# Turning the inputs of a new batch in four pieces of one PSUM bank instead of two of two banks, and reading the first batch's inputs in two halves

## The chip, the cores and the metric

The kernel runs on one core of a Trainium2 chip. The metric is the device time of one execution in microseconds (us); the time before is the median of three runs. The engines are TensorE (PE, with its weight loads as PEld), VectorE (DVE), ScalarE (ACT), GpSimd (POOL) and SyncE (SP), whose queue issues most of the DMAs.

## The reference

One transformer layer over `query` of shape (4, 1024, 256) in float32: causal attention with 16 heads of 128, a layer norm, a mixture of 8 experts (two per token) with a shared expert, and another layer norm.

```python
q = (query @ w_q + b_q).reshape(B_, T_, NUM_HEADS, HEAD_SIZE)
k = (query @ w_k + b_k).reshape(B_, T_, NUM_HEADS, HEAD_SIZE)
v = (query @ w_v + b_v).reshape(B_, T_, NUM_HEADS, HEAD_SIZE)
logits = jnp.einsum('bthd,bThd->bhtT', q, k) * jax.lax.rsqrt(jnp.float32(HEAD_SIZE))
logits = logits - 10000000000.0 * (1.0 - mask)          # mask: i >= j
weights = jax.nn.softmax(logits, axis=-1)
attn = jnp.einsum('bhtT,bThd->bthd', weights, v).reshape(B_, T_, NUM_HEADS * HEAD_SIZE)
x = _layernorm(x + attn @ w_o + b_o)
x = _layernorm(x + ffn(x))                              # routed and shared experts
```

## The kernel before

**Tiling.** Attention is done batch by batch (4 batches), and within a batch by pairs of heads (8 pairs), which makes 32 pairs in a row. Every float32 operand of a product is split in two float32r parts, `high` (written by ACT) and `low` (what is left, written by DVE), and each product is made of three matmuls: this is `three()` at L724. The inputs of one batch, turned so that the 256 features lie on the partitions, are `xT[high]` and `xT[low]`, each 128 partitions x 2 feature chunks `c` x 1024 tokens. All q, k and v projections of a batch read them.

**One pair** is the list of steps in `TENSOR_ORDER`, in the order in which PE does them: `s` a row block of scores (PE L798), `t` a turn of probabilities (PE L808), `p` probabilities times v (PE L727 into `unitP`), `q`, `k`, `v`, `o` the projections (PE L727 into `banks`), `a` and `b` being the halves of 512 tokens. The list is written so that a pair's projections for the next pair (`q2a`, `k2a`, `q2b`, `k2b`) stand among its own scores and products. The `place` of a step is its index in the list.

**Order on ACT and DVE.** `engine_order` (L188) sorts the same steps for ACT and DVE by place plus a lag from `SCALAR_LAG` or `VECTOR_LAG`: ACT copies a projection 2 places after PE made it, does the exponential of a score row 4 places after, and so on. Each engine then works strictly through its list, and waits on semaphores where an input isn't there.

**PSUM.** Scores and projections share four banks of 512 columns (`banks`), given out by `attention_schedule` to the step whose banks were used longest ago. A step waits until what last lay in its bank has been read (`free`: `exp_done`, `proj_low_done`, `output_added` or `xt_low_done`).

**The new batch.** In the last pair of a batch (`LAST_STEPS`) the inputs of the next batch are turned. They lie in `x_stage` (1 MB, loaded by `load_x` at L624 long before). Two steps of kind `x` stand directly ahead of `q2a`: step `c` turns 8 blocks of 128x128 into two banks (PE L750), ACT copies 1024 columns to `xT_high` (L856), DVE subtracts to `xT_low` (L921). `q2a` is the first step that reads the new `xT`; it waits for both `xT_low` (`xt_low_done`). This happens three times, near 453, 932 and 1410 us. In `engine_order` the `x` steps are a part of their own: nothing of the other steps passes them on ACT or DVE.

**The start.** A first block loads, on SP's queue, `x_stage`, the first q and k weights and the three biases; PE turns the biases, ACT copies them. Then all engines meet, and a second block begins in which PE does the `BEFORE` steps: the two `x` steps and the four projections `q0a k0a q0b k0b` of the first pair. POOL splits the weights (`wqk`) meanwhile.

Of the kernel before, what the change touches and what calls it, by code (L numbers as in the profile page):

```python
# [24 lines left out]
F32 = mybir.dt.float32  # L25
# [3 lines left out]
ACT = mybir.ActivationFunctionType  # L29
# [29 lines left out]
SCALAR_LAG = {"norm": 0, "keep": 0, "row": 2.0, "softmax": 0, "x": 0, "q": 2.0, "k": 2.0, "v": 2.0, "score": 4.0, "turn": 1.5, "unit_end": 0.5}  # L59
VECTOR_LAG = {"stats": 0, "moments": 0, "row": 3.0, "logit": 2.0, "shift": 0, "pick": 0, "rank": 2.0, "slots": 0, "x": 0, "q": 3.0, "k": 3.0, "v": 3.0, "o": 2.0, "score": 1.0, "inverse": 5.0, "turn": 2.5, "unit_end": 1.5}  # L60
# [14 lines left out]
def attention_schedule(refresh=False, first=False, route=0):  # L75
# [54 lines left out]
    if refresh:  # L130
        at = next(k for k, s in enumerate(steps) if s["kind"] == "q" and s["head"] == 2)
        steps[at:at] = [dict(kind="x", c=c, bank=2 * c, banks=2, frees=("xt_low_done", c + 1), place=at) for c in range(2)]
# [55 lines left out]
def engine_order(steps, lag):  # L188


    items, part = [], 0
    for k, s in enumerate(steps):
        part += (s["kind"] == "x") != (k > 0 and steps[k - 1]["kind"] == "x")
        kinds = [s["kind"]] + ["inverse"] * (s["kind"] == "score") + ["unit_end"] * (s["kind"] == "pv" and s["last"])
        items += [((part, s["place"] + lag[kind]), kind, s) for kind in kinds if kind in lag]
# [238 lines left out]
def layer(nc, query, w_q, b_q, w_k, b_k, w_v, b_v, w_o, b_o, w_router, we_gate, we_up, we_down,  # L434
# [31 lines left out]
    BEFORE = [dict(s, free={}) for s in X_STEPS] + HEAD  # L466
# [11 lines left out]
    with ctx:  # L478
# [46 lines left out]
        xt_full = counted("xt_full", DC)  # L525
        xt_high = counted("xt_high", DC)
        xt_low_done = counted("xt_low_done", DC)
        x_staged = sem("x_staged")
# [40 lines left out]
        with ExitStack() as st:  # L569
# [54 lines left out]
            def load_x(sp, b):  # L624
                sp.dma_start(x_stage[:, :, 0:D], query[bass.ds(b, 1)].rearrange("o (t p) d -> p (o t) d", p=P)
                             ).then_inc(x_staged, 16)


            with nc.Block() as block:
                @block.sync  # L630
                def _(sp):

                    load_x(sp, 0)
                    load_qk(sp, 0, 0)
                    for m, bias in enumerate((b_q, b_k, b_v)):
                        sp.dma_start(bias_rows[m * H:(m + 1) * H, :], bias.rearrange("(h d) -> h d", d=HD)).then_inc(bias_in, 16)

# [31 lines left out]
            with nc.Block() as block:  # L669
                @block.sync  # L670
                def _(sp):
# [38 lines left out]
                    sp.wait_ge(xt_full, at("xt_full", 0, DC))  # L710
                    load_x(sp, 1)
                    with sp.Fori(0, B - 2) as b:
                        rest_of_batch(b)
                        wait_alone(sp, passed, xt_full, at("xt_full", b + 1, DC))
# [1140 lines left out]
```

## Time and profile before

| | us |
|---|---|
| median of 3 runs (2261.46 to 2262.87) | 2262.32 |
| the profiled execution, its time | 2262.44 |
| its span | 2260.7 |
| PE busy | 2160.3 (96%) |
| DVE busy | 1635.7 (72%) |
| ACT busy | 1277.5 (57%) |
| POOL busy | 856.0 (38%) |
| mean granted TensorE clock | 0.984 |

The span goes from the first to the last instruction; 1.7 us lie outside it. Times in the trace are counted from the span's start. A busy share is a mean over stages: what a stall costs is read at the place where it is. PE's granted clock is given as a share of 2.4 GHz.

### The profile page before, as it was taken

Reading aid. Unit: us, or ns where it says so; the run is one execution under the profiler, and the core shown is the slowest. Engines: PE = TensorE matmul, PEld = TensorE weight load, DVE = VectorE, ACT = ScalarE, POOL = GpSimd, SP = SyncE. Lnnn points to the kernel's source line nnn. Section 1 sums busy time; section 2 is a strip of 40 time slices with the busy share of each in tenths; the row PEclk is TensorE's granted clock in tenths of the full one; section 3 lists DMA queues with packets and bytes.
Section 4 is the critical chain, followed back from the end, with each engine's and each line's share of the span. In section 5 each row is a group of like instructions: output and inputs, shape, how many; then the busy total and the mean of one; then the engine's idle time right before and its main releaser. Section 6 shows DMA issues by size and latency. Waiting matters only on the chain. (4 is left out here: it accounts for less than half of the span.)

```text
span 2260.7 us, 47341 instructions
## 1 busy us (share of the span) xinstructions
PE 2160.3 (96%) x13613; PEld 1934.9 (86%) x13613; DVE 1635.7 (72%) x4579; ACT 1277.5 (57%) x2771; POOL 856.0 (38%) x1030
## 2 busy tenths in 40 slices
PE   7999999999999999999999999999999999869996
PEld 6899999988888999898888998888899998659985
DVE  5777777778777777777777777787777776655557
ACT  4555555555645555556555556556555555526654
POOL 3333333324326333234245333343363332354454
PEclk9999999999999999999999999999999999789998
DMA  3001000010001100100002000100010000233453
GB/s 102 19 19 37 19 19 19 19 34 20 20 15 40 57 19 19 34 25 20 12 23 72 19 19 19 38 16 20 20 58 19 19 14 5 73 99 123 123 185 105
DMA packets 96532, 92.43 MB, mean 41 GB/s; under 512 B 7528, under 2 KB 87928, under 8 KB 96344
## 3 DMA queue, kind: packets, MB, share of 16 engines
q1 hardware_dynamic: 89864, 72.40, 10.8%
q0 software_dynamic: 6480, 17.77, 2.1%
q8 instruction: 89, 1.46, 0.3%
q14 instruction: 99, 0.81, 0.1%
HBM read 66.07 MB, written 24.07 MB: 40 GB/s over the span
## 5 line engine op out<-in xcount | busy, mean ns | idle before, releaser
L1033 POOL TENSOR_SCALAR probs<-probs,inverse 128x128 f32<-128x128 f32 (+7 forms) x512 | 381.9, 748 | 793.7 <-DVE inverse L957 793.1
L874 ACT ACTIVATE probs<-banks,shift 128x128 f32<-128x128 f32 (+7 forms) x512 | 379.2, 741 | 266.9 <-DVE shift L951 262.5
L880 ACT ACTIVATE probsT_high<-turnP 128x512 fp32r<-128x512 f32 (+2 forms) x640 | 322.8, 531 | 180.9 <-PE turnP L808 173.7
L961 DVE TENSOR_TENSOR probsT_low<-turnP,probsT_high 128x512 fp32r<-128x512 f32 (+2 forms) x640 | 375.4, 604 | 21.1 <-ACT probsT_high L880 15.5
L808 PE MATMUL turnP<-ident,probs 128*128 128x128 f32 x2304 | 339.3, 272 | 0.3 <-issue 0.3
L948 DVE TENSOR_REDUCE row_max<-banks 128x1 f32<-128x128 f32 (+6 forms) x448 | 307.4, 686 | 0.0
L808 PEld LDWEIGHTS turnP<-ident,probs 128*128 128x128 f32 x2304 | 276.0, 140 | 31.0 <-issue 0.5
L727 PE MATMUL unitP<-probsT_high,v_low 128*128 128x512 f32 (+2 forms) x640 | 252.7, 395 | 12.0 <-DVE probsT_low L961 11.4
L798 PE MATMUL banks<-kT_high,qT_high 128*128 128x512 f32 (+2 forms) x768 | 235.6, 361 | 11.1 <-DVE qT_low L927 3.8
L727 PE MATMUL unitP<-probsT_low,v_high 128*128 128x512 f32 (+2 forms) x640 | 230.5, 360 | 0.0
L727 PE MATMUL unitP<-probsT_high,v_high 128*128 128x512 f32 (+2 forms) x640 | 230.1, 360 | 0.0
L727 PE MATMUL banks<-xT_high,wqk_low 128*128 128x512 f32 x520 | 213.3, 410 | 10.8 <-DVE xT_low L921 10.2
L798 PE MATMUL banks<-kT_high,qT_low 128*128 128x512 f32 (+2 forms) x768 | 221.4, 342 | 0.0
L798 PE MATMUL banks<-kT_low,qT_high 128*128 128x512 f32 (+2 forms) x768 | 221.1, 342 | 0.0
L945 DVE CUSTOM_DVE_ANT_0 banks<-banks,maskneg 128x128 f32<-128x128 f32 x512 | 151.2, 295 | 82.5 <-PE banks L798 71.1
L727 PE MATMUL banks<-xT_low,wqk_high 128*128 128x512 f32 x520 | 206.9, 398 | 0.0
L727 PE MATMUL banks<-xT_high,wqk_high 128*128 128x512 f32 x520 | 206.8, 398 | 0.0
L927 DVE SCALAR_TENSOR_TENSOR qT_low<-banks,bias_cols,qT_high 128x512 fp32r<-128x512 f32 x130 | 97.6, 751 | 121.5 <-ACT qT_high L860 120.8
L860 ACT ACTIVATE qT_high<-banks,bias_cols 128x512 fp32r<-128x512 f32 x130 | 89.5, 689 | 135.7 <-PE banks L727 134.6
L927 DVE SCALAR_TENSOR_TENSOR kT_low<-banks,bias_cols,kT_high 128x512 fp32r<-128x512 f32 x130 | 97.6, 751 | 79.8 <-ACT kT_high L860 79.8
L798 PEld LDWEIGHTS banks<-kT_low,qT_high 128*128 128x128 f32 x768 | 135.3, 188 | 19.2
L727 PE MATMUL banks<-wo_high,headT_low 128*128 128x256 f32 x512 | 149.9, 293 | 0.6 <-ACT probs L874 0.6
(263 smaller groups left out, 5240.2 us busy)
## 6 DMA issues: line engine op xcount, KB each, us to landing
x_stage<-x_disp SPq DMA_DIRECT2D x71, 129.0 KB
raw_wqk<-in_L_attn_w_q SPq DMA_DIRECT2D x66, 128.0 KB, 2.2
raw_wqk<-in_L_attn_w_k SPq DMA_DIRECT2D x66, 128.0 KB, 2.3
raw_wv<-in_L_attn_w_v SPq DMA_DIRECT2D x33, 256.0 KB, 2.9
raw_wo<-in_L_attn_w_o SPq DMA_DIRECT2D x32, 256.0 KB, 2.6
w_routed<-y_rows SPq DMA_DIRECT2D x8, 1024.0 KB, 13.7
x_stage<-in_L_attn_query SPq DMA_DIRECT2D x4, 1024.0 KB, 5.5
stream<-in_L_attn_query SPq DMA_DIRECT2D x4, 1024.0 KB, 5.6
```

The source lines that it names most:

```text
L727: made = pe.matmul(dst, a[x][ra], b[y][rb], start=first and j == 0, stop=last and j == 2)
L798: made = pe.matmul(slot[:, at0 + lo:at0 + hi], qT[h][x][:, qi * P:(qi + 1) * P], kT[h][y][:, lo:hi], start=j == 0, stop=j == 2)
L808: made = pe.transpose(turned_block(s)[0][:, (i - first) * P:(i - first + 1) * P], probs[g][:, i, kb * P:(kb + 1) * P], ident[:])
L860: act.activation(dst[:, s["part"] * BANK:(s["part"] + 1) * BANK], slot, ACT.Identity, bias=bias_cols[:, "qk".index(kind), head_at(n, s["he ...
L874: act.activation(probs[quad][:, i, 0:keys], slot[:, at0:at0 + keys], ACT.Exp, bias=shift[:, row:row + 1], scale=SCALE, accum_out=row_sum[: ...
L880: act.activation(high, source, ACT.Copy).then_inc(turn_high, 1)
L927: dve.scalar_tensor_tensor(low[:, r], slot, bias_cols[:, "qk".index(kind), head_at(n, s["head"])], high[:, r].bitcast(F32), ALU.add, ALU.s ...
L945: made = dve.tensor_tensor_reduce(diagonal, diagonal, maskneg[:], 1.0, -3e38, ALU.add, ALU.max, row_max[:, 0, row:row + 1])
L948: made = dve.reduce_max(row_max[:, 1, row:row + 1], slot[:, at0:at0 + qi * P], AX.X)
L961: dve.tensor_tensor(low, source, high.bitcast(F32), ALU.subtract).then_inc(turn_low_done, 1)
L1033: pool.tensor_scalar(r, r, inverse[:, row:row + 1], 1.0, ALU.mult, ALU.mult).then_inc(divided, 1)
```

## The change

Four things are changed.

1. In the last pair of a batch there are four `x` steps in place of two. Each turns four blocks (512 tokens, the half `half`, of feature chunk `c`) into one bank: pieces 1 and 2 are the first 512 tokens, pieces 3 and 4 the second. They are laid at places 49.5, 52.5, 56.5 and 57.5, in banks 0, 1, 2 and 1; `q2a` is place 56.
2. `engine_order` sorts `x` steps among all others, with lags of 1 (ACT) and 2 (DVE).
3. `q2a` waits for two of the four pieces, `q2b` (and `q0b` at the start) for all four.
4. `x_stage` is loaded in two halves, each with a semaphore. At the start the order on SP's queue becomes first half, biases, weights, second half.

```diff
-SCALAR_LAG = {..., "x": 0, ...}
+SCALAR_LAG = {..., "x": 1.0, ...}
-VECTOR_LAG = {..., "x": 0, ...}
+VECTOR_LAG = {..., "x": 2.0, ...}
...
     if refresh:
-        at = next(k for k, s in enumerate(steps) if s["kind"] == "q" and s["head"] == 2)
-        steps[at:at] = [dict(kind="x", c=c, bank=2 * c, banks=2, frees=("xt_low_done", c + 1), place=at) for c in range(2)]
+        for nth, (place, bank) in enumerate(((49.5, 0), (52.5, 1), (56.5, 2), (57.5, 1))):
+            at = next(k for k, s in enumerate(steps) if s["place"] > place)
+            steps.insert(at, dict(kind="x", nth=nth, half=nth // 2, c=nth % 2, bank=bank, banks=1, frees=("xt_low_done", nth + 1), place=place))
...
-    items, part = [], 0
-    for k, s in enumerate(steps):
-        part += (s["kind"] == "x") != (k > 0 and steps[k - 1]["kind"] == "x")
+    items = []
+    for s in steps:
...
-        items += [((part, s["place"] + lag[kind]), kind, s) for kind in kinds if kind in lag]
+        items += [(s["place"] + lag[kind], kind, s) for kind in kinds if kind in lag]
...
-    BEFORE = [dict(s, free={}) for s in X_STEPS] + HEAD
+    BEFORE = [dict(s, free={}, bank=s["nth"], place=s["nth"]) for s in X_STEPS] + HEAD
...
-            def load_x(sp, b):
-                sp.dma_start(x_stage[:, :, 0:D], query[bass.ds(b, 1)].rearrange("o (t p) d -> p (o t) d", p=P)
-                             ).then_inc(x_staged, 16)
+            def load_x(sp, b, half):
+                blocks = slice(half * TB // 2, (half + 1) * TB // 2)
+                sp.dma_start(x_stage[:, blocks, 0:D], query[bass.ds(b, 1)].rearrange("o (t p) d -> p (o t) d", p=P)[:, blocks, :]
+                             ).then_inc(x_staged[half], 16)
...
-                    load_x(sp, 0)
-                    load_qk(sp, 0, 0)
+                    load_x(sp, 0, 0)
                     for m, bias in enumerate((b_q, b_k, b_v)):
                         sp.dma_start(bias_rows[m * H:(m + 1) * H, :], bias.rearrange("(h d) -> h d", d=HD)).then_inc(bias_in, 16)
+                    load_qk(sp, 0, 0)
+                    load_x(sp, 0, 1)
...
                                 if s["c"] == 0:
-                                    pe.wait_ge(x_staged, batch * 16 + 16)
-                                for t in range(TB):
+                                    pe.wait_ge(x_staged[s["half"]], batch * 16 + 16)
+                                for t in range(TB // 2):
...
-                                    if batch is not None and h == 0:
-                                        pe.wait_ge(xt_low_done, at("xt_low_done", batch, DC))
+                                if batch is not None and h == 0 and kind == "q":
+                                    pe.wait_ge(xt_low_done, at("xt_low_done", batch, DC * (half + 1)))
```

How the instructions stand is shown at three places. First PE in the last pair of a batch, around `q2a`, before. `L798` are scores, `L808` turns of probabilities, `L750` the turns of the new inputs, `L727 ... xT_high,wqk_low` the projection `q2a`.

```order
1241 L798 MATMUL banks<-kT_high,qT_high 128x512 [waits output_added]
1242 L798 MATMUL banks<-kT_low,qT_high 128x512
1243 L798 MATMUL banks<-kT_high,qT_low 128x512
1244 L808 MATMUL turnP<-ident,probs 128x128 x11
1245 L736 REGISTER_ALU
1246 L748 ISA [waits exp_done]
1247 L750 MATMUL banks<-ident,x_stage 128x128 [waits x_staged]
1248 L750 MATMUL banks<-ident,x_stage 128x128 x7
1249 L736 REGISTER_ALU
1250 L750 MATMUL banks<-ident,x_stage 128x128 [waits exp_done]
1251 L750 MATMUL banks<-ident,x_stage 128x128 x7
```

The same stretch of PE now (four lines further down in the file: `L754` turns the inputs, `L812` the probabilities, `L731` is the projection).

```order
1250 L740 REGISTER_ALU
1251 L754 MATMUL banks<-ident,x_stage 128x128 [waits exp_done]
1252 L754 MATMUL banks<-ident,x_stage 128x128 x3
1253 L812 MATMUL turnP<-ident,probs 128x128 x11
1254 L740 ISA
1255 L761 REGISTER_ALU [waits xt_low_done]
1256 L763 REGISTER_ALU [waits wqk0_ready]
1257 L731 MATMUL banks<-xT_high,wqk_low 128x512 [waits xt_low_done]
```

Before, all 16 turns stood between the 11 turns of probabilities and `q2a`. Now the 11 turns of probabilities stand between piece 2 and `q2a`; piece 1 is two steps further up, pieces 3 and 4 behind `q2a`.

Second, ACT in the same stretch, before. `L874` are the exponentials of score rows, `L880` copies of turned probabilities, `L856` the copy of the turned inputs.

```order
358 L874 ACTIVATE probs,row_sum<-banks,shift 128x256 [waits shift_ready]
359 L872 REGISTER_ALU
360 L874 ACTIVATE probs,row_sum<-banks,shift 128x384 [waits shift_ready]
361 L879 REGISTER_ALU
362 L880 ACTIVATE probsT_high<-turnP 128x512 [waits turned]
363 L879 REGISTER_ALU
364 L880 ACTIVATE probsT_high<-turnP 128x512 [waits turned]
365 L872 REGISTER_ALU
366 L874 ACTIVATE probs,row_sum<-banks,shift 128x512 [waits shift_ready]
```

And ACT now (`L878` exponentials, `L884` copies of probabilities, `L860` inputs).

```order
357 L859 ISA
358 L860 ACTIVATE xT_high<-banks 128x512 [waits xt_full]
359 L876 REGISTER_ALU
360 L878 ACTIVATE probs,row_sum<-banks,shift 128x256 [waits shift_ready]
361 L859 REGISTER_ALU
362 L860 ACTIVATE xT_high<-banks 128x512 [waits xt_full]
363 L876 REGISTER_ALU
364 L878 ACTIVATE probs,row_sum<-banks,shift 128x384 [waits shift_ready]
```

Piece 1 stands ahead of the exponential of 256 columns, piece 2 ahead of that of 384; before, both copies came behind all four exponentials of the group.

Third, SP's queue at the start, before.

```order
1 L625 DMA x_stage<-in_L_attn_query 128x8x256
2 L616 DMA raw_wqk<-in_L_attn_w_q 128x2x128
3 L616 DMA raw_wqk<-in_L_attn_w_k 128x2x128
4 L636 DMA bias_rows<-in_L_attn_b_q 16x128
5 L636 DMA bias_rows<-in_L_attn_b_k 16x128
6 L636 DMA bias_rows<-in_L_attn_b_v 16x128
```

And now.

```order
1 L626 DMA x_stage<-in_L_attn_query 128x4x256
2 L636 DMA bias_rows<-in_L_attn_b_q 16x128
3 L636 DMA bias_rows<-in_L_attn_b_k 16x128
4 L636 DMA bias_rows<-in_L_attn_b_v 16x128
5 L616 DMA raw_wqk<-in_L_attn_w_q 128x2x128
6 L616 DMA raw_wqk<-in_L_attn_w_k 128x2x128
7 L626 DMA x_stage<-in_L_attn_query 128x4x256
```

The biases have moved from behind 1 MB of inputs and 256 KB of weights to behind 512 KB of inputs, and the second half of the inputs is last.

## Rows read from the trace of the kernel before

**Rows 1.** What PE waited for: total us, times, longest us.

```profile
PE unitP L727 <- DVE probsT_low L961: 11.4, 13, 2.0
PE banks L727 <- DVE xT_low L921: 10.2, 4, 2.6
```

**Rows 2.** Windows: length, busy us of PE, PEld, DVE, ACT, POOL; clock, DMA, GB/s.

```profile
300.00:400.00 100.00, 100.00 (x643) 90.58 (x642) 75.95 (x215) 58.75 (x128) 31.89 (x41) 1.00 0.06 18
900.00:1000.00 100.00, 97.20 (x622) 87.67 (x621) 73.81 (x205) 56.61 (x122) 31.02 (x39) 1.00 0.09 28
```

**Rows 3.** PE in order of time, third refresh: start, us, work, [idle before].

```profile
1407.14 0.33 PE L798 MATMUL banks<-kT_high,qT_high 128*128 128x384 f32 x1
1408.36 0.39 PE L798 MATMUL banks<-kT_high,qT_high 128*128 128x512 f32 x1
1409.06 1.36 PE L808 MATMUL turnP<-ident,probs 128*128 128x128 f32 x11
1410.26 1.04 PE L750 MATMUL banks<-ident,x_stage 128*128 128x128 f32 x8
1411.50 1.09 PE L750 MATMUL banks<-ident,x_stage 128*128 128x128 f32 x8 [0.20 <-ACT probs L874]
1415.18 0.50 PE L727 MATMUL banks<-xT_high,wqk_low 128*128 128x512 f32 x1 [2.59 <-DVE xT_low L921]
1417.35 0.39 PE L727 MATMUL unitP<-probsT_high,v_low 128*128 128x512 f32 x1
1418.29 0.54 PE L798 MATMUL banks<-kT_high,qT_high 128*128 128x384 f32 x2
```

**Rows 4.** ACT in order of time, third refresh.

```profile
1408.94 0.58 ACT L874 ACTIVATE probs<-banks,shift 128x384 f32<-128x384 f32 x1 [0.77 <-DVE shift L951]
1409.69 1.08 ACT L880 ACTIVATE probsT_high<-turnP 128x512 fp32r<-128x512 f32 x2
1411.69 1.96 ACT L856 ACTIVATE xT_high<-banks 128x1024 fp32r<-128x1024 f32 x2
```

**Rows 5.** DVE in order of time, third refresh.

```profile
1409.41 0.30 DVE L945 CUSTOM_DVE_ANT_0 banks<-banks,maskneg 128x128 f32<-128x128 f32 x1 [0.44 <-PE banks L798]
1410.41 1.27 DVE L961 TENSOR_TENSOR probsT_low<-turnP,probsT_high 128x512 fp32r<-128x512 f32 x2
1412.77 2.36 DVE L921 TENSOR_TENSOR xT_low<-banks,xT_high 128x1024 fp32r<-128x1024 f32 x2 [0.35 <-ACT xT_high L856]
```

**Rows 6.** First refresh: two PE instructions, the window behind; and a window elsewhere.

```profile
457.80 0.61 PE L727 MATMUL banks<-xT_high,wqk_low 128*128 128x512 f32 x1 [2.59 <-DVE xT_low L921]
461.55 0.39 PE L727 MATMUL unitP<-probsT_high,v_low 128*128 128x512 f32 x1
458.00:460.00 2.00, 2.00 (x6) 1.51 (x6) 0.00 (x0) 0.00 (x0) 0.00 (x0) 0.51 0.00 0
650.00:660.00 10.00, 7.98 (x32) 6.12 (x31) 7.00 (x20) 3.92 (x8) 5.48 (x7) 0.83 0.10 26
```

**Rows 7.** All engines in order of time, at the start.

```profile
3.41 0.42 SPq L636 DMA_DIRECT2D bias_rows<-in_L_attn_b_v  x1
7.76 0.34 PE L642 MATMUL turnP<-ident,bias_rows 48*128 48x48 f32 x1 [7.76 <-DMA bias_rows<-in_L_attn_b_v]
8.81 3.65 PE L750 MATMUL banks<-ident,x_stage 128*128 128x128 f32 x16 [0.70 <-PEq L629]
9.59 1.27 POOL L1024 TENSOR_TENSOR wqk_low<-raw_wqk,wqk_high 128x512 fp32r<-128x512 f32 x1
14.92 0.76 PE L727 MATMUL banks<-xT_high,wqk_low 128*128 128x512 f32 x1 [2.46 <-DVE xT_low L921]
17.61 0.45 PE L727 MATMUL banks<-xT_high,wqk_low 128*128 128x512 f32 x1
```

**Rows 8.** Windows at the start (last number: GB/s), and the inputs' time to landing.

```profile
0.00:4.00 4.00, 0.00 (x0) 0.00 (x0) 0.00 (x0) 1.28 (x1) 1.58 (x10) 1.00 0.46 123
6.50:7.00 0.50, 0.00 (x0) 0.00 (x0) 0.00 (x0) 0.00 (x0) 0.00 (x0) 1.00 0.09 22
x_stage<-in_L_attn_query SPq DMA_DIRECT2D x1, 1024.0 KB, 5.6
```

More of the change, by code:

```diff
@@ L56 @@
 TURN_BUFFERS = 3
-SCALAR_LAG = {"norm": 0, "keep": 0, "row": 2.0, "softmax": 0, "x": 0, "q": 2.0, "k": 2.0, "v": 2.0, "score": 4.0, "turn": 1.5, "unit_end": 0.5}
-VECTOR_LAG = {"stats": 0, "moments": 0, "row": 3.0, "logit": 2.0, "shift": 0, "pick": 0, "rank": 2.0, "slots": 0, "x": 0, "q": 3.0, "k": 3.0, "v": 3.0, "o": 2.0, "score": 1.0, "inverse": 5.0, "turn": 2.5, "unit_end": 1.5}
+SCALAR_LAG = {"norm": 0, "keep": 0, "row": 2.0, "softmax": 0, "x": 1.0, "q": 2.0, "k": 2.0, "v": 2.0, "score": 4.0, "turn": 1.5, "unit_end": 0.5}
+VECTOR_LAG = {"stats": 0, "moments": 0, "row": 3.0, "logit": 2.0, "shift": 0, "pick": 0, "rank": 2.0, "slots": 0, "x": 2.0, "q": 3.0, "k": 3.0, "v": 3.0, "o": 2.0, "score": 1.0, "inverse": 5.0, "turn": 2.5, "unit_end": 1.5}
 def first_column(s):
@@ L524, in layer @@
         raw_o = sem("raw_o")
[L525 to L528, printed above, removed]
+        xt_full = counted("xt_full", 2 * DC)
+        xt_high = counted("xt_high", 2 * DC)
+        xt_low_done = counted("xt_low_done", 2 * DC)
+        x_staged = [sem(f"x_staged{half}") for half in range(2)]
         consts_in = sem("consts_in")
@@ L709, in _ @@
                         loads(g, g, g + 1)
[L710 to L711 removed]
+                    sp.wait_ge(xt_full, at("xt_full", 0, 2 * DC))
+                    load_x(sp, 1, 0)
+                    load_x(sp, 1, 1)
                     with sp.Fori(0, B - 2) as b:
                         rest_of_batch(b)
[L714 removed]
+                        wait_alone(sp, passed, xt_full, at("xt_full", b + 1, 2 * DC))
                         wait_alone(sp, passed, rt.sems["a_sent"], (b + 1) * rt.per["a_sent"])
[L716 removed]
+                        load_x(sp, b + 2, 0)
+                        load_x(sp, b + 2, 1)
                     rest_of_batch(B - 2)
@@ L747, in run @@
                                 if s["c"] == 0:
-                                    pe.wait_ge(x_staged, batch * 16 + 16)
-                                for t in range(TB):
+                                    pe.wait_ge(x_staged[s["half"]], batch * 16 + 16)
+                                for t in range(TB // 2):
                                     made = pe.transpose(slot[:, t * P:(t + 1) * P],
-                                                        x_stage[:, t, s["c"] * P:(s["c"] + 1) * P], ident[:])
+                                                        x_stage[:, s["half"] * TB // 2 + t, s["c"] * P:(s["c"] + 1) * P], ident[:])
                                 made.then_inc(xt_full, 1)
@@ L854, in run @@
                             if kind == "x":
-                                act.wait_ge(xt_full, at("xt_full", batch, s["c"] + 1))
-                                act.activation(xT[0][:, s["c"], :], slot, ACT.Copy).then_inc(xt_high, 1)
+                                act.wait_ge(xt_full, at("xt_full", batch, s["nth"] + 1))
+                                act.activation(xT[0][:, s["c"], s["half"] * BANK:(s["half"] + 1) * BANK], slot, ACT.Copy).then_inc(xt_high, 1)
                             elif kind in "qk":
@@ L918, in run @@
                             if kind == "x":
-                                c = s["c"]
-                                dve.wait_ge(xt_high, at("xt_high", batch, c + 1))
-                                dve.tensor_tensor(xT[1][:, c, :], slot, xT[0][:, c, :].bitcast(F32),
+                                c, r = s["c"], slice(s["half"] * BANK, (s["half"] + 1) * BANK)
+                                dve.wait_ge(xt_high, at("xt_high", batch, s["nth"] + 1))
+                                dve.tensor_tensor(xT[1][:, c, r], slot, xT[0][:, c, r].bitcast(F32),
                                                   ALU.subtract).then_inc(xt_low_done, 1)
```

1 line of the change is left out of this document (removed).

## The prediction

> **What bounds the kernel now.** The page comes first: PE is busy 96% of the span, DVE 72%, ACT 57%. A mean says little, so the second view is the list of what PE waited for [rows 1]. Two entries are much larger than the rest. The first, 11.4 us in 13 waits for turned probabilities, has no part in the change. The second is 10.2 us in 4 waits, 2.6 us at the longest, in which a projection waited for `xT_low`. Those four are the start and the three places where a new batch is turned.
>
> The third view is windows of 100 us. In attention's ordinary pairs PE is busy 100.00 of 100 us, while DVE has 76 [rows 2]: PE is the bound there, the others have room, and what is taken off PE's path comes off the time. The window with a refresh in it has 97.20, so 2.80 us are missing, and they are all at the refresh. There the timeline shows how [rows 3]: PE does the 11 turns of probabilities, then 16 turns of inputs (with 0.20 idle between the two eights), and then stands 2.59 us until `q2a` starts at 1415.18. ACT meanwhile copies 2 x 1024 columns in 1.96 us from 1411.69 [rows 4], and DVE subtracts them in 2.36 us from 1412.77 to 1415.13 [rows 5]. It is a plain chain PE, ACT, DVE, PE with nothing beside it on PE. The attention stages are followed by the experts, which begin when the last pair is done, so a saving in any of them should reach the end.
>
> The start is the fourth view [rows 7]. Nothing runs until the biases are in (7.76), all engines then meet, the turns of the inputs begin at 8.81 and end at 12.46, and `q0a` starts at 14.92.
>
> **The refresh, step by step (three times).** One turn costs PE 0.109 us: 11 from 1409.06 to 1410.26 [rows 3]. There are 16 before and 16 after, 1.75 us of PE either way. What changes is what stands behind them.
>
> Take the times of the third refresh. Piece 1 is laid in front of the score at 1407.14 and costs 0.44, so the score of 1408.36 starts at 1408.80, and piece 2, where the turns of probabilities were (1409.06), runs from 1409.50 to 1409.94. The 11 turns follow, to 1411.14: then PE is ready for `q2a`. What `q2a` needs is the low part of pieces 1 and 2. Turned results are taken up 0.17 after the next could start (the eight of 1410.26 end at 1411.30, 1.04 later, where 8 x 0.109 is 0.87). So ACT has piece 2 at 1410.1 and copies 512 columns in 0.54 (half of 1.08 [rows 4]), until 1410.7. DVE is then still busy with the row maximum of the score of 512, which it began at 1409.41 before and left at 1410.41 [rows 5]; now it begins at 1409.95 (0.44 later for PE, and behind the subtraction of piece 1) and ends at 1410.95. The subtraction of 512 columns takes 0.64 (half of 1.27 [rows 5]), which gives 1411.6, and PE sees it 0.05 later. `q2a` starts at 1411.7 in place of 1415.18, after a wait of some 0.5.
>
> That is 3.5 us earlier. Pieces 3 and 4 now stand behind `q2a`, 8 x 0.109 = 0.9, so the next score, at 1418.29 before [rows 3], starts at 1415.7: **2.6 us for each refresh, 7.8 for three.** The ends: with no wait at `q2a` it would be 3.1 each. If `q2a` waited as long as the old stall, 2.6, it would be 0.5; the row nearest is the working just shown, and I take 2.6.
>
> What is late next. ACT now works strictly through a list in which piece 2 stands ahead of the exponential of 384 columns. That exponential started at 1408.94 [rows 4]; it will wait for PE's piece 2 and its copy, until 1410.7. It is 1.8 late. Two copies (1.08) and the exponential of 512 follow, done by 1413.3. The score that needs this bank comes at 1415.7, so 2.4 us of room. The closest is piece 4: turned by 1414.8, copied by 1415.5, subtracted behind `q2a`'s low part by 1416.4. The second of the two scores, 0.96 behind the first, needs its bank at 1416.6. Room 0.2. If that cover is gone, each 0.1 us more on DVE is 0.1 on PE. The extra instructions (two copies of 512 for each one of 1024) cost ACT 4 x 0.54 - 1.96 = 0.2 and DVE 4 x 0.64 - 2.36 = 0.2; both lie beside PE and are in the times above. POOL and SP keep their order; the transfers of a later batch are issued long before they are read, as two of 512 KB for one of 1 MB.
>
> **The clock behind the first refresh.** In the first refresh the stall was followed by a window with a granted clock of 0.51 [rows 6]: PE ran at 1.2 GHz. Nine matmuls of 512 columns took from 457.80 to 461.55, 3.75 us; the same nine took from 1415.18 to 1417.35, 2.17 us, in the third [rows 3]. With a wait of 0.5 instead of 2.6 and 0.2 I expect no fall. **1.6 us,** or nothing if a fall comes all the same.
> The Trainium skill (TensorE: Matmul & The Clock Gate, Part 1: The HAM clock gate) says that the window in which activity is counted runs freely, so that the point of the change differs from run to run. The trace agrees, since two equal stalls had no fall and one did. By that rule this 1.6 belongs to the profiled execution rather than to the change, and the sum would be 14.1 in place of 15.7.
>
> **The start.** The biases landed with the last data, 4.3 us after their issue at 3.41. By 4.00 the DMAs had moved 123 x 4 = 492 KB [rows 8], so the first half of `x_stage` (524 thousand bytes) will be through at 4.1. In the old order data ended at about 6.7 (22 GB/s from 6.5 on, [rows 8]) and the last bias counted as landed at 7.7, 1.0 later; so the biases land at about 5.2 and PE turns them at 5.25 in place of 7.76. The rest of the meeting takes as long as it did (7.76 to 8.81), and piece 1 starts at 6.3. Pieces 1 and 2 need 8 x 0.215 = 1.7 (16 took 3.65, end to end, with the last ending 0.2 late [rows 7]), to 8.0. The second half of the inputs is issued at 3.9; all 1.3 MB are still through at about 6.7 to 7.0, landed by 7.7, so pieces 3 and 4 follow at once, to 9.75. Weights: POOL's second half of the split ended at 10.86, 2.05 after the old 8.81, so 8.35 now. The low part of piece 2 is there at about 9.6. `q0a` starts at 9.75 in place of 14.92: **5.2 us.** The low end: if the second half alone takes the 5.6 us that 1 MB took to land [rows 8], it is there at 9.5, `q0a` starts at 11.2, and 3.7 are left.
> The Trainium skill (DMA: Bandwidth & Descriptors, Rules for kernel authors) asks for 1 MiB or more in a DMA for full bandwidth, which speaks against the halves. No row here shows halves; by the rule the start would come nearer to 3.7 than to 5.2, and the sum would be 14.2.
>
> In the old order `q0a` began with six matmuls at 1.2 GHz, 14.92 to 17.61 = 2.7 us, after a pause of 2.46; at 0.23 each (2.17 / 9, the 9 of the third refresh) they need 1.4 to 1.5. Now PE will have worked without a pause since 6.3 when `q0a` begins. Between 0 and 1.2 us more, and I take **1.0**. The first pair after that moves as a whole: its waits are for ACT, DVE and PE, which all move.
>
> **The sum.** 7.8 + 1.6 + 5.2 + 1.0 = 15.6. The profiled execution took 2262.44 (span 2260.7 and 1.7 outside), so 2246.8. It is within 0.12 us of the median 2262.32, so the same number stands for the median.
>
> **The rivals.**
> *Given back on DVE (20%).* The room of 0.2 at the second score is gone, and `q2a`'s wait is longer, because ACT stands for PE's pieces while exponentials queue up. For it: the 1.8 us by which an exponential is late. Against it: DVE has idle time of 0.44 there and 24% over all [rows 2, 5]. Price: some 1.5 us of each refresh. 15.6 - 4.5 = 11.1: 2251.3.
> *The start moves little (10%).* The biases land late whatever is in front of them, 4.3 after their issue is then a cost of its own (issued by 2.3, landed at 6.6), or the second half is late. 7.76 becomes 6.7, and `q0a` starts at 11.2 at best: 3.7 and none of the clock's 1.0. 15.6 - 2.5 = 13.1: 2249.3.
> *The clock moves elsewhere (12%).* PE's clock fell also at 650 us (0.83 over 10 us [rows 6], which is 1.7 us lost), where a later pair stalls. With everything earlier, a fall may come where none was, or stay at one refresh. 1.6 less: 2248.4; by the free-running windows of the skill's page cited above it could be either sign.
> *Slower (3%).* Place: ACT in the last pair. If each piece's copy holds up the row maxima, exponentials and POOL's divisions in turn, so that scores and products behind wait each for one more round (PE, DVE, ACT), PE loses what it won. Such a round is about 1.7. From three rounds in each refresh (5.1 against 2.6 + (1.6 + 6.2) / 3 = 5.2) the gain is gone; at four, 6.8, the kernel takes 2262.4 + 4.8 = 2267.2. Against it: the score that needs the late bank has 2.4 of room.
> *It does nothing that counts (3%).* The experts' stage ends at a time set by something else, such as a transfer; then within 0.2%, say 2260. No view shows such a thing.
>
> **How the numbers follow.** The forecast has the remaining 52%, with a range of its own from 2244.5 to 2248.4 or so. The best end is 3.1 x 3 + 1.6 + 5.2 + 1.2 = 17.3: 2245.1, and 1.7 more if a fall of the clock elsewhere goes: 2243.4. The worst that I take in is both the first and second rival, 8.6: 2253.8. The range is 2243.4 to 2254. A difference of 0.2% is 4.5 us, about what a measurement can tell: faster 0.93, same 0.05, slower 0.02.
>
> **What would show it.** In the profile after, each refresh should have PE waiting under 1 us at the first projection from the new `xT`, two blocks of 4 turns ahead of the 11 and two behind, the score pair following without a wait, and 100 us windows with a refresh at 99 or more. No window at half clock behind it. At the start PE's first instruction should come at 5.2, the first turn of inputs at 6.3, `q0a` near 9.8. It would be wrong if PE waits over 1.5 us for `xT_low` in a refresh, if new waits for exponentials appear at the scores, if the biases land after 6.5, or if PE's waits elsewhere grow by what was won.

## The result, and the profile after

The changed kernel takes 2245.17 us (median of 5 runs, 2243.40 to 2251.56) against 2262.87 (median of 5 runs, 2261.46 to 2270.33) of the kernel before, compared on one chip. The ratio of times is 0.9922, with a 95% interval of 0.9906 to 0.9939: 14 to 21 us less. In a second comparison, of 6 runs with 17 of before, the medians were 2248.17 and 2262.72, ratio 0.9933 (0.9920 to 0.9946). The profiled execution took 2247.89 us, with a span of 2246.1: 14.6 less than before.

**The refresh.** This is PE in order of time in the third refresh (start, us, work, idle before), and the rows answer to [rows 3]. `L754` turns inputs, `L812` probabilities, `L802` are scores, `L731` projections and products with v.

```profile
1394.44 0.60 PE L754 MATMUL banks<-ident,x_stage 128*128 128x128 f32 x4
1394.79 0.42 PE L802 MATMUL banks<-kT_high,qT_high 128*128 128x384 f32 x1
1396.11 0.39 PE L802 MATMUL banks<-kT_high,qT_high 128*128 128x512 f32 x1
1396.80 0.60 PE L754 MATMUL banks<-ident,x_stage 128*128 128x128 f32 x4
1397.24 1.36 PE L812 MATMUL turnP<-ident,probs 128*128 128x128 f32 x11
1398.89 0.50 PE L731 MATMUL banks<-xT_high,wqk_low 128*128 128x512 f32 x1 [0.29 <-DVE xT_low L925]
1400.40 0.60 PE L754 MATMUL banks<-ident,x_stage 128*128 128x128 f32 x4
1401.54 0.60 PE L754 MATMUL banks<-ident,x_stage 128*128 128x128 f32 x4
1402.92 0.54 PE L802 MATMUL banks<-kT_high,qT_high 128*128 128x384 f32 x2
1403.89 0.40 PE L802 MATMUL banks<-kT_high,qT_high 128*128 128x512 f32 x1
```

From piece 1 to `q2a` it is 4.45 us; from the same place to `q2a` it was 1415.18 - 1407.14 = 8.04. To the next score it is 8.48 in place of 11.15, so 2.67 less. PE's idle time of 2.59 + 0.20 has become 0.29, and the two scores at the end follow each other without a wait.

ACT and DVE in the same stretch, answering to [rows 4, 5]:

```profile
1397.44 0.60 ACT L860 ACTIVATE xT_high<-banks 128x512 fp32r<-128x512 f32 x1 [1.31 <-PE banks L754]
1397.93 0.58 ACT L878 ACTIVATE probs<-banks,shift 128x384 f32<-128x384 f32 x1
```

```profile
1396.56 0.69 DVE L925 TENSOR_TENSOR xT_low<-banks,xT_high 128x512 fp32r<-128x512 f32 x1
1397.24 0.28 DVE L949 CUSTOM_DVE_ANT_0 banks<-banks,maskneg 128x128 f32<-128x128 f32 x1
1398.15 0.68 DVE L925 TENSOR_TENSOR xT_low<-banks,xT_high 128x512 fp32r<-128x512 f32 x1
1402.28 0.74 DVE L931 SCALAR_TENSOR_TENSOR qT_low<-banks,bias_cols,qT_high 128x512 fp32r<-128x512 f32 x1
1402.94 0.68 DVE L925 TENSOR_TENSOR xT_low<-banks,xT_high 128x512 fp32r<-128x512 f32 x1
```

ACT stood 1.31 us for PE's piece 2, with the exponential of 384 columns behind it. DVE did piece 1, then the row maximum, then piece 2 from 1398.15, and PE took `q2a` up at 1398.89, right behind it: DVE is what is last at `q2a`. Piece 4 was done at 1403.62, 0.27 before the second score wanted its bank.

Windows of 100 us, answering to [rows 2], show a refresh at 99.7 and an ordinary stretch at 100 as before:

```profile
300.00:400.00 100.00, 100.00 (x639) 90.42 (x638) 75.42 (x214) 58.54 (x128) 32.48 (x41) 1.00 0.05 16
900.00:1000.00 100.00, 99.72 (x641) 89.95 (x640) 75.79 (x208) 59.27 (x128) 35.23 (x43) 1.00 0.09 28
```

**The start,** PE and the landing times, answering to [rows 7, 8]:

```profile
5.45 0.34 PE L644 MATMUL turnP<-ident,bias_rows 48*128 48x48 f32 x1 [5.45 <-DMA bias_rows<-in_L_attn_b_v]
6.49 3.88 PE L754 MATMUL banks<-ident,x_stage 128*128 128x128 f32 x16 [0.70 <-PEq L630]
10.02 0.78 PE L731 MATMUL banks<-xT_high,wqk_low 128*128 128x512 f32 x1
11.00 0.39 PE L731 MATMUL banks<-xT_low,wqk_high 128*128 128x512 f32 x1
17.76 0.39 PE L802 MATMUL banks<-kT_high,qT_high 128*128 128x256 f32 x1 [1.56 <-DVE kT_low L931]
x_stage<-in_L_attn_query SPq DMA_DIRECT2D x2, 512.0 KB, 4.2
```

The biases come 2.31 earlier, `q0a` 4.90 earlier, and without a wait: the turns of pieces 3 and 4 cover what ACT and DVE do to 1 and 2. PE stood 0.2 between piece 2 and piece 3, until the second half of the inputs landed at 8.36 (in the row of 16 turns this time is inside the 3.88; landings here and below are the times of the last semaphore event of a transfer). From the third matmul on (11.00) the matmuls follow each other by 0.23 us, which is full clock, where six were slow before (0.43 apart), so the first scores, at 23.52 before, start 5.76 earlier.

**Where the time went.** ACT's copy of a finished unit (`headT_high`) is at the same 128 places of both programs, so the difference of its start times shows how much has been won up to there. It was worked out in this way for each kernel below.

| won since the start, us | at 48 | 445 | 476 | 924 | 954 | 1370 | 1432 | 1584 | 1617 | 1912 | end |
|---|---|---|---|---|---|---|---|---|---|---|---|
| changed kernel | 5.75 | 5.94 | 10.19 | 10.16 | 12.85 | 12.70 | 15.36 | 15.81 | 13.95 | 13.93 | 14.6 |

(Columns are times of before.) The start gives 5.9. The first refresh gives 4.25, the others 2.69 and 2.66: the first has the 1.6 of the clock in it.

Between refreshes there are small moves, the same in each batch. Up to 0.46 is won behind the refresh (one wait of 0.30 for an exponential, at 555.11 before, is gone). Then 0.37 is lost in the routing pairs: these are three pairs of the second, third and fourth batch each, into which the steps that choose the experts for the batch before are laid. In the second of them PE waits longer for turned probabilities than before:

```profile
640.59 0.50 PE L727 MATMUL unitP<-probsT_high,v_low 128*128 128x512 f32 x1 [0.46 <-DVE probsT_low L961]
```

```profile
630.31 0.49 PE L731 MATMUL unitP<-probsT_high,v_low 128*128 128x512 f32 x1 [0.82 <-DVE probsT_low L965]
```

It is so in the traces of all the kernels below but that of before, also where the refresh is the old one, so it does not come from the four pieces; its cause is not shown.

In the fourth batch the loss in the routing pairs is 1.86, so some 1.5 more. The granted clock tells why. Window of after, then the same place of before:

```profile
1568.00:1576.00 8.00, 7.87 (x52) 7.74 (x53) 4.19 (x12) 2.00 (x5) 1.90 (x2) 0.79 0.04 11
```

```profile
1583.60:1591.60 8.00, 7.65 (x58) 7.39 (x59) 5.54 (x17) 2.81 (x7) 1.91 (x2) 1.00 0.08 22
```

PE has about the same work there (52 and 58 matmuls in 8 us), but in this execution of the changed kernel the clock fell to 1.2 GHz at 1570.83, for 3.4 us. The longest wait in the 7 us ahead of it was one of 0.50, with 16 short matmuls of the choice of experts behind it:

```profile
1568.13 0.27 PE L344 MATMUL banks<-a_router,a_tokT_high 128*128 128x16 f32 x1 [0.50 <-DVE kT_low L931]
```

The same wait of 0.51 stands at 1583.95 in the trace of before, and there the clock did not fall.

### The profile page after: what moved, and what is told of

Its sections match the earlier page's. It is cut to its first block and busy times, and to the rows that moved or that the text cites. A ratio compares the mean times of both kernels' runs of the same rounds, so it can differ in the third digit from the quotient of the medians.

```text
span 2246.1 us, 47392 instructions
## 1 busy us (share of the span) xinstructions
PE 2159.2 (96%) x13613; PEld 1935.4 (86%) x13613; DVE 1636.6 (73%) x4587; ACT 1279.3 (57%) x2779; POOL 859.2 (38%) x1030
## 5 line engine op out<-in xcount | busy, mean ns | idle before, releaser
L878 ACT ACTIVATE probs<-banks,shift 128x128 f32<-128x128 f32 (+7 forms) x512 | 379.6, 742 | 257.2 <-DVE shift L955 253.1
L884 ACT ACTIVATE probsT_high<-turnP 128x512 fp32r<-128x512 f32 (+2 forms) x640 | 323.3, 532 | 181.5 <-PE turnP L812 169.2
L812 PE MATMUL turnP<-ident,probs 128*128 128x128 f32 x2304 | 339.3, 272 | 0.0
L812 PEld LDWEIGHTS turnP<-ident,probs 128*128 128x128 f32 x2304 | 275.8, 140 | 30.1
L731 PE MATMUL unitP<-probsT_high,v_low 128*128 128x512 f32 (+2 forms) x640 | 253.0, 395 | 14.8 <-DVE probsT_low L965 14.1
L802 PE MATMUL banks<-kT_high,qT_high 128*128 128x512 f32 (+2 forms) x768 | 235.7, 361 | 10.0 <-DVE qT_low L931 3.8
L731 PE MATMUL unitP<-probsT_low,v_high 128*128 128x512 f32 (+2 forms) x640 | 230.5, 360 | 0.0
L731 PE MATMUL unitP<-probsT_high,v_high 128*128 128x512 f32 (+2 forms) x640 | 229.9, 359 | 0.0
L802 PE MATMUL banks<-kT_high,qT_low 128*128 128x512 f32 (+2 forms) x768 | 221.4, 342 | 0.0
L802 PE MATMUL banks<-kT_low,qT_high 128*128 128x512 f32 (+2 forms) x768 | 221.1, 342 | 0.0
L731 PE MATMUL banks<-xT_high,wqk_low 128*128 128x512 f32 x520 | 212.8, 409 | 1.4 <-DVE xT_low L925 0.9
L731 PE MATMUL banks<-xT_high,wqk_high 128*128 128x512 f32 x520 | 206.2, 397 | 0.0
L731 PE MATMUL banks<-xT_low,wqk_high 128*128 128x512 f32 x520 | 205.5, 395 | 0.0
L802 PEld LDWEIGHTS banks<-kT_low,qT_high 128*128 128x128 f32 x768 | 135.4, 188 | 19.0
L731 PE MATMUL banks<-wo_high,headT_low 128*128 128x256 f32 x512 | 150.3, 294 | 0.6 <-ACT probs L878 0.6
```

Source lines behind the costliest of these rows:

```text
L731: made = pe.matmul(dst, a[x][ra], b[y][rb], start=first and j == 0, stop=last and j == 2)
L802: made = pe.matmul(slot[:, at0 + lo:at0 + hi], qT[h][x][:, qi * P:(qi + 1) * P], kT[h][y][:, lo:hi], start=j == 0, stop=j == 2)
L812: made = pe.transpose(turned_block(s)[0][:, (i - first) * P:(i - first + 1) * P], probs[g][:, i, kb * P:(kb + 1) * P], ident[:])
L878: act.activation(probs[quad][:, i, 0:keys], slot[:, at0:at0 + keys], ACT.Exp, bias=shift[:, row:row + 1], scale=SCALE, accum_out=row_sum[: ...
L884: act.activation(high, source, ACT.Copy).then_inc(turn_high, 1)
```

## The experiments

Of what each won, the table under the last one has the same columns as above.

**The changed kernel and the kernel before once more,** unchanged.

> The changed kernel once more. Theory: start 5.9 and three refreshes of 2.7 are fixed, 14.0 in all; what differs from run to run is the number of 3.4 us stretches at half clock (1.7 us each). No such stretch begins behind a refresh; there are 3 or 4 behind the stalls of the routing pairs. Rival: the refreshes have some too, in this run or the number is the same in every run.

> The kernel before once more. Theory (a stall of 2.8 us at a refresh is sometimes followed by a stretch at half clock, by chance of where it falls): of its three refreshes some other number than the one of the first profile are followed by it. Rival (it belongs to the first refresh alone): the first again, the other two not.

The changed kernel (2248.67 us in this profile) again had no slow stretch behind a refresh, and 4 in attention in all, each in a routing pair, three of them at the same places as in its first profile. So the first half of the rival (refreshes have such stretches too) falls. The second (the same number in every run) holds for this kernel's two traces, 4 and 4, though not for those of the kernel before. The start, said to be fixed at 5.9, gave 6.4. The kernel before (2267.20 us) had 7, behind the first and the second refresh and five in routing pairs, where its first profile had 4, behind the first refresh and three in routing pairs. The falls in routing pairs are at two places. One is behind a wait of 2.03 (1596.64 in the first profile of the changed kernel); the other is behind the wait of 0.50 just shown. Over the twelve traces of this document the first place had a fall in 30 of 36 cases, the second in 13 of 36. This is the window behind its second refresh, clock 0.72, against 1.00 in the first profile:

```profile
938.00:944.00 6.00, 5.06 (x17) 4.14 (x18) 1.63 (x2) 1.07 (x3) 0.00 (x0) 0.72 0.01 3
```

So the rival of a fall that belongs to the first refresh is out. The large table below shows the three stretches that this execution had more than the first: 1.54, 1.60 and 1.74 lost, of the 5.0 that it was behind when attention ended (the last column but one of the times).

**The new start with the old refresh.** 2259.39 us (median of 11 runs), ratio to before 0.9979 (0.9968 to 0.9989).

```diff
     if refresh:
-        for nth, (place, bank) in enumerate(((49.5, 0), (52.5, 1), (56.5, 2), (57.5, 1))):
...
+        at = next(k for k, s in enumerate(steps) if s["kind"] == "q" and s["head"] == 2)
+        steps[at:at] = [dict(kind="x", nth=2 * c + 1, half=0, c=c, whole=True, bank=2 * c, banks=2, frees=("xt_low_done", 2 * c + 2), place=at) for c in range(2)]
```

> The start of the changed kernel (halves, biases early, four pieces) with the old refresh (two steps of 8 turns directly ahead of q2a). Theory 1 (start and refresh are separate, PE-bound sums): the first scores start at 17.8 us and everything stays 5.8 to 6.0 us earlier until the first refresh; each refresh again has PE waiting 2.6 + 0.2 us; the time is 5.9 less than before, about 2256.5, give or take 1.7 for each stretch at half clock more or less. Rival (the first pair's early lead is used up in waits later in attention): under 3 us of it are left at 430 us.

5.52 at the first scores' unit, 5.69 still there at 445: the rival falls, a pair bound by PE passes on what the start has won. Each refresh waits as before, 2.66 and 0.20:

```profile
1413.20 0.50 PE L731 MATMUL banks<-xT_high,wqk_low 128*128 128x512 f32 x1 [2.66 <-DVE xT_low L927]
1412.00:1418.00 6.00, 4.80 (x16) 3.81 (x17) 1.90 (x3) 0.73 (x2) 0.00 (x0) 0.72 0.01 3
```

In this execution all three refreshes were followed by half clock (0.72 over the 6 us in the second row). With 8 slow stretches in attention against 4, the lead of 5.7 was gone by its end (-1.44 at 1912). The medians differ by 3.3; the interval of the ratio stands for 2.5 to 7.2 us less, and the 5.9 lie within.

**The old order of SP's queue.**

```diff
                     load_x(sp, 0, 0)
-                    for m, bias in enumerate((b_q, b_k, b_v)): ...
-                    load_qk(sp, 0, 0)
                     load_x(sp, 0, 1)
+                    load_qk(sp, 0, 0)
+                    for m, bias in enumerate((b_q, b_k, b_v)): ...
```

> The changed kernel with the biases behind the inputs and weights again on SP's queue (first half, second half, weights, biases). It parts the start's gain in what the order of the queue brings and what the four pieces bring. Theory: biases land at 7.7 us, the first turn starts at 8.8, the first projection at 12.3 (14.92 before, 10.02 in the changed kernel), the first scores at 20.1 (23.52 and 17.76): 2.3 for the queue, 2.6 for the pieces, 0.8 for the clock. Rival (the pieces bring nothing without the early data): the first projection at 14 or later.

```profile
7.65 0.34 PE L644 MATMUL turnP<-ident,bias_rows 48*128 48x48 f32 x1 [7.65 <-DMA bias_rows<-in_L_attn_b_v]
12.14 0.77 PE L731 MATMUL banks<-xT_high,wqk_low 128*128 128x512 f32 x1
19.81 0.38 PE L802 MATMUL banks<-kT_high,qT_high 128*128 128x256 f32 x1 [1.56 <-DVE kT_low L931]
```

First projection at 12.14, first scores at 19.81: the theory to 0.3 us. The pieces with the clock bring 3.7 (23.52 - 19.81), and the place of the biases 2.1 more (19.81 - 17.76). At `q0a`, where the rise of the clock doesn't count yet, it is 2.8 and 2.1. The inputs in two halves one behind the other were in at 6.18, where 1 MB in one piece was in at 6.39 (0.81 + 5.6): cutting the transfer cost nothing.

**Pieces 1 and 2 directly ahead of `q2a`.**

```diff
-        for nth, (place, bank) in enumerate(((49.5, 0), (52.5, 1), (56.5, 2), (57.5, 1))):
+        for nth, (place, bank) in enumerate(((55.25, 0), (55.5, 1), (56.5, 2), (57.5, 1))):
```

> The changed kernel with pieces 1 and 2 directly ahead of q2a (behind the 11 turns of probabilities), 3 and 4 as they are. Theory 1 (the gain of a refresh comes from other PE work between the turns and their first reader): PE waits about 2.2 us for xT_low at q2a, and a refresh brings 0.7 in place of 2.7 us. Rival (cutting in four and leaving two behind q2a is what brings it): PE waits under 1 us and a refresh brings 2 or more.

```profile
1400.71 1.36 PE L812 MATMUL turnP<-ident,probs 128*128 128x128 f32 x11
1401.91 1.04 PE L754 MATMUL banks<-ident,x_stage 128*128 128x128 f32 x8
1405.42 0.79 PE L731 MATMUL banks<-xT_high,wqk_low 128*128 128x512 f32 x1 [2.48 <-DVE xT_low L925]
```

PE waited 2.48 us, and the second refresh, which no fall of the clock touches in either kernel, brought 0.52 (7.81 to 8.33) in place of 2.69. Cutting in four and leaving two pieces behind `q2a` brings a fifth of the gain; the rest needs other PE work between the turns and their reader. (Where the pieces move on PE they move in the lists of ACT and DVE too, so this run does not price PE's work alone. The next one keeps PE's order.) The third refresh, 0.84 behind in the table, had a stretch at half clock, from 1405.0. The Trainium skill (Perfetto Trace Analysis, Optimizing Scalar/DVE Operations) says that breaking up instructions may let work be completed sooner when ACT and DVE are not saturated but cause gaps elsewhere. This run agrees, with 0.5 us of it, and shows that this alone was the small part.

**The old rule for the order on ACT and DVE.**

```diff
-    items = []
-    for s in steps:
+    items, part = [], 0
+    for k, s in enumerate(steps):
+        part += (s["kind"] == "x") != (k > 0 and steps[k - 1]["kind"] == "x")
...
-        items += [(s["place"] + lag[kind], kind, s) for kind in kinds if kind in lag]
+        items += [((part, s["place"] + lag[kind]), kind, s) for kind in kinds if kind in lag]
```

> The changed kernel with PE's order kept and the old rule for ACT and DVE (the steps x are a part of their own, which nothing passes). Theory: ACT copies piece 2 only behind the exponential of 512 columns, some 1.3 us later, so PE waits 1.6 to 1.9 us at q2a and a refresh brings 1.3 us. Rival (PE's places alone decide): the wait stays at 0.3 and a refresh brings 2.7.

```profile
1404.14 0.50 PE L732 MATMUL banks<-xT_high,wqk_low 128*128 128x512 f32 x1 [2.00 <-DVE xT_low L926]
```

```profile
1402.10 0.69 ACT L879 ACTIVATE probs<-banks,shift 128x512 f32<-128x512 f32 x1 [0.38 <-DVE shift L956]
1402.78 0.59 ACT L861 ACTIVATE xT_high<-banks 128x512 fp32r<-128x512 f32 x1
```

ACT copies piece 2 behind the exponential of 512 columns, PE waits 2.00, and a refresh brings 0.90 (8.38 to 9.28). I expected a wait of 1.6 to 1.9 and a gain of 1.3. PE's places without the new order on ACT and DVE bring a third.

**Piece 3 ahead of `q2a`,** run twice, the second time against the kernel before.

```diff
-        for nth, (place, bank) in enumerate(((49.5, 0), (52.5, 1), (56.5, 2), (57.5, 1))):
+        for nth, (place, bank) in enumerate(((49.5, 0), (52.5, 1), (55.5, 2), (57.5, 1))):
```

> The changed kernel with piece 3 ahead of q2a (place 55.5) to fill the 0.45 us that PE still waits there. Theory: piece 3 waits some 0.2 us for the exponential whose bank it takes, q2a no longer waits, and each refresh brings 0.2 us more (0.6 in all). Rival: the bank comes late, PE waits 0.5 or more at piece 3 and nothing is won.

> The kernel with piece 3 ahead of q2a again, timed. Theory: each refresh is 0.3 us shorter than in the changed kernel, as the first trace showed (its wait at q2a is gone), 0.9 in all, which is less than the executions of one kernel differ: their times go up and down by the stretches at half clock, most of all in the experts' stage. Its median is some 1 to 3 us under the changed kernel's. Rival (the 2240 us of its first execution are its own, so its median is there): 2241 or less.

```profile
1395.67 1.36 PE L812 MATMUL turnP<-ident,probs 128*128 128x128 f32 x11
1397.09 0.66 PE L754 MATMUL banks<-ident,x_stage 128*128 128x128 f32 x4
1399.66 0.60 PE L754 MATMUL banks<-ident,x_stage 128*128 128x128 f32 x4
```

Piece 3 starts 1.42 behind the 11 turns, where these need 1.20, and there is no wait at `q2a`. A refresh brings 2.99 (second and third), 0.3 more each. Its first execution took 2240.13, but timed it has a median of 2244.65 (2242.88 to 2246.49, 4 runs), ratio to before 0.9913 (0.9895 to 0.9930): the 2240 was not the kernel's. That is 0.5 under the changed kernel's 2245.17 and 3.5 under its 2248.17, where I expected 1 to 3. Against the changed kernel the intervals overlap; that it is 0.9 us faster rests on the traces alone.

**The biases on ACT's queue, and the biases first on SP's** (the latter with piece 3 ahead of `q2a`).

```diff
                 def _(act):
+                    for m, bias in enumerate((b_q, b_k, b_v)):
+                        act.dma_start(...)
```

```diff
+                    for m, bias in enumerate((b_q, b_k, b_v)): ...
                     load_x(sp, 0, 0)
-                    for m, bias in enumerate((b_q, b_k, b_v)): ...
```

> The changed kernel with the three biases issued on ACT's queue at the same time as the inputs on SP's. Theory (the start now hangs on the landing of the biases, 5.45 us, and the meeting of the engines behind it): they land at 3.9 to 4.5 us, the first turn starts 1.0 us later, and all is 1.0 to 1.3 us earlier from there on. Rival (the first half of the inputs or the weights are then late, landing at 5.0 or after): under 0.5 us.

> The same with the three biases issued ahead of the first half of the inputs on SP's queue. Theory (the meeting of the engines waits for the biases, the first turn behind it for the first half): biases land at 4.1 us in place of 5.3, the first half at 6.1, the first turn starts at 6.1 in place of 6.4, and 0.3 us are won. Rival (what is issued first has to wait for the queue's first fetch anyway, and the inputs are 1.5 us later): the first turn starts after 6.6 and the kernel loses.

Both expectations fell. On ACT's queue the biases were issued from 0.81 to 1.84 and landed at 6.49, a microsecond later than in the changed kernel, and all is 1.0 later. The trace of the DMA packets shows those of ACT's queue from 2.31 to 5.88, among the packets of the inputs and weights on SP's; with the biases first on SP's queue the same packets ran from 1.85 to 2.96. Issued first on SP's, they landed at 3.33, but:

```profile
3.33 0.34 PE L644 MATMUL turnP<-ident,bias_rows 48*128 48x48 f32 x1 [3.33 <-DMA bias_rows<-in_L_attn_b_v]
6.23 1.97 PE L754 MATMUL banks<-ident,x_stage 128*128 128x128 f32 x8 [2.56 <-DMA x_stage<-in_L_attn_query]
9.29 1.97 PE L754 MATMUL banks<-ident,x_stage 128*128 128x128 f32 x8 [1.09 <-DMA x_stage<-in_L_attn_query]
10.90 0.78 PE L731 MATMUL banks<-xT_high,wqk_low 128*128 128x512 f32 x1
```

The first half is there at 6.23, as expected, and the second only at 9.29, which I had left out: 5.5 us after its issue, where in the changed kernel a half takes 3.8 to 4.6. `q0a` starts at 10.90 and 1.3 to 2.1 us are lost. SP issued the second half at 3.71, much as in the changed kernel (3.75). But the first half ahead of it was issued at 2.19 in place of 0.81, and the landings, in the order of the queue, are all later: the first half by 1.5 (6.18 for 4.64), the weights by 0.9 (7.11 for 6.17), the second half by 0.9 (9.24 for 8.36). The weights were as late as the half behind them, so the later issue of the first half accounts for it. Whether the second block's transfers, which SP now issues 2 us earlier, add something was not tested by itself. Timed, the kernel has 2244.82 (2243.64 to 2251.47), ratio 0.9924 (0.9908 to 0.9939).

**All of them,** in us won against the first profile of before. The last two columns have the number of stretches at half clock in attention (without the start) and the us at half clock in the experts' stage:

| | 48 | 445 | 476 | 924 | 954 | 1370 | 1432 | 1912 | end | half clock: attention | experts, us |
|---|---|---|---|---|---|---|---|---|---|---|---|
| before | 0 | 0 | 0 | 0 | 0 | 0 | 0 | 0 | 0 | 4 stretches | 60.5 |
| before again | -0.10 | -0.12 | -0.13 | -1.67 | -3.27 | -5.01 | -5.03 | -5.01 | -4.8 | 7 | 64.1 |
| changed | 5.75 | 5.94 | 10.19 | 10.16 | 12.85 | 12.70 | 15.36 | 13.93 | 14.6 | 4 | 63.0 |
| changed again | 6.29 | 6.42 | 10.68 | 10.67 | 13.35 | 13.58 | 16.29 | 14.95 | 13.8 | 4 | 61.6 |
| start only | 5.52 | 5.69 | 5.67 | 5.48 | 3.81 | 2.06 | 0.36 | -1.44 | 3.3 | 8 | 56.4 |
| old queue | 3.72 | 3.81 | 8.08 | 8.25 | 10.96 | 11.05 | 13.73 | 13.92 | 16.5 | 3 | 55.6 |
| ahead of q2a | 5.30 | 5.41 | 7.51 | 7.81 | 8.33 | 8.35 | 7.50 | 7.62 | 12.4 | 4 | 53.5 |
| own part | 5.76 | 5.87 | 8.23 | 8.38 | 9.28 | 9.16 | 10.03 | 10.15 | 10.6 | 3 | 63.0 |
| piece 3 | 6.49 | 6.63 | 11.20 | 11.16 | 14.15 | 14.26 | 17.25 | 17.37 | 22.3 | 3 | 53.3 |
| piece 3 again | 6.07 | 6.21 | 10.77 | 10.83 | 13.80 | 13.89 | 16.86 | 17.05 | 16.0 | 3 | 62.1 |
| biases on ACT | 4.76 | 4.91 | 9.19 | 9.44 | 12.10 | 12.32 | 15.02 | 15.26 | 19.7 | 3 | 53.3 |
| biases first | 4.41 | 4.54 | 9.11 | 7.84 | 10.83 | 11.12 | 14.11 | 14.36 | 18.8 | 4 | 53.5 |

## Why the prediction was right

**The refresh, 2.6 each.** Right in size and in its steps. `q2a` waits 0.29 in the trace, which is 1398.89 - (1397.24 + 1.20) = 0.45 of lost time, where I had 0.5; DVE comes last as the working had it, and each refresh brings 2.66 to 2.69. That more PE work had to stand between the turns and `q2a`, and that ACT and DVE had to take the pieces in turn with the rest, is shown by the two runs in which one of them is missing: 0.5 and 0.9 in place of 2.7.

**The room of 0.2 at the second score.** It was 0.27 in the third refresh, and no refresh shows a wait there. Giving back on DVE did not happen, nor did the slower end: the exponential came 1.7 late (1.8 in the working) and cost nothing.

**The start, 5.2 and 1.0.** `q0a` came 4.9 earlier. It is 0.3 short of the working because the biases landed at 5.45 and not 5.2, and because PE stood 0.2 for the second half, in at 8.36 where the working had it by 7.7. The clock gave 0.9 (5.76 - 4.90), and that this is so near to 1.0 is luck. Seven traces have this same start (all but those of before, the old queue and the two with moved biases). Their `q0a` lies between 9.66 and 10.02, but from there to the first scores the clock gave between 0.05 (pieces 1 and 2 ahead of `q2a`) and 1.3 (the repetition, piece 3). Where it gave 0.05, the first six matmuls of `q0a` were still slow, although PE had worked on with hardly a pause since 6.22. So work without a pause, the reason that the prediction gave, was not enough for the term. The rule of the Trainium skill (DMA: Bandwidth & Descriptors, Rules for kernel authors) that asks for a large DMA would have given about 3.7: here the halves landed 3.8 and 4.6 us after issue where 1 MB took 5.6, and with the old queue two halves were in 0.2 earlier than the whole. So the measurement decides against its weight in this place.

**The clock, 1.6 at the first refresh.** The step was right and the rival to it was right as well. The stall of 2.6 was followed by half clock in 1 of 3 refreshes of the first profile of before, 2 of 3 of the second and 3 of 3 of the start alone, 6 of 9; in the seven executions that wait 0.3 or not at all at `q2a` (the changed kernel and its repetition, the old queue, the two runs with piece 3 ahead, the biases on ACT's queue, the biases first; 21 refreshes) it never was. So the change does save this, on average 6/9 x 1.65 x 3 = 3.3 us, of which the profiled before shows one 1.6. But the profiled execution of the changed kernel had an additional fall in a routing pair, some 1.5, that the one of before had not. In this pair of traces the two cancel, by chance.

**The sum.** 15.6 was forecast, 14.6 is the difference of the two spans. Start 5.9, refreshes 4.25 + 2.69 + 2.66, 0.2 lost up to the third refresh and 0.45 won behind it, 1.86 lost in the last routing pairs (1.5 of it by the clock), and 0.6 won in the experts' stage. The medians differ by 17.7 and, in the second comparison, by 14.6. They can't tell the terms: the executions of one kernel lie 8 us apart (2243.4 to 2251.6). The last two columns of the table say from where. In the experts' stage the time at half clock is either 53 to 57 us or 60 to 64, in kernels whose experts' stage is the same program, and the former are those that won 2.6 to 4.9 us between 1912 and the end, while the latter won between -1.2 and 0.7. I had left this stage out as one that moves as a whole; it belonged in the range as a term of its own, and it is larger than the one I had for the clock. Three numbers of the working are slips, without weight for the sum: 15.6 - 1.6 is 14.0 and not 14.1 ("in place of 15.7" should be 15.6), 15.6 - 1.5 is 14.1 and not 14.2, and 2.17 / 9 is 0.24 and not 0.23.

The Trainium skill (TensorE: Matmul & The Clock Gate, Part 1: The HAM clock gate) says that the point at which the clock changes differs from run to run. These runs agree: two executions of the same kernel before had 4 and 7 slow stretches in attention, and two of the one with piece 3 had 53.3 and 62.1 us in the experts' stage.

**What stays open.** Why the packets of the biases on ACT's queue are served so late, though issued earlier; why PE's wait in the second routing pair grew from 0.46 to 0.82; and what share, if any, the second block's transfers have in the late second half of the last run.

## What to carry to other kernels

When a bound engine waits for its own product to come back through two others, count the work that the bound engine could do in between, and lay that much of it between maker and first reader; then look at the queues of the other two, since the pieces must be taken up there in the same place, or two thirds of the gain stay away. Cut the product so that the first reader needs only its first part. Where executions of one kernel differ by more than the terms, compare the start times of one instruction at many places of the two traces: that gives each term to 0.1 us, and the clock's part by itself.

## What the runs showed of the hardware

These small transfers were late by what had been issued ahead of them, not by their size: 8 KB of bias took 4.3 us behind 1.3 MB (3.8 when issued half a microsecond later), 3.1 behind 512 KB and 1.6 with only the other biases in front. A queue of their own did not help: issued from ACT, at the same time as the inputs and weights from SP, the last took from 1.84 to 6.49, 4.65. Moving the biases ahead of all did not help, since the inputs then became what is waited for.

A stall of 2.6 us on PE can cost more than itself: in 6 of 9 cases 3.4 us at half clock followed, which cost 1.6 to 1.7. The length of the wait alone does not tell. At the refresh a wait of 2.48 had a fall in 1 of 3 cases, one of 2.00 in 0 of 3 and one of 0.3 or none in 0 of 21; in the routing pairs a wait of 2.03 had one in 30 of 36, and one of 0.50 with short matmuls behind it still in 13 of 36.
